# Scores in pairs, probabilities times V in threes, and a router that sums in PSUM

**Trace summary.** The page is one execution under the profiler, slowest core; times in us unless marked ns, Lnnn a source line. Parts: engine busy times, 40 slices in busy tenths (PEclk is TensorE's granted clock), DMA queues, the critical chain, the costliest instruction groups (busy, mean ns, idle before and its releaser), DMA issues.

```text
span 1039.5 us, 35428 instructions
## 1 busy us (share of the span) xinstructions
PE 887.2 (85%) x11866; PEld 616.5 (59%) x11867; DVE 769.2 (74%) x2202; ACT 652.1 (63%) x1409; POOL 593.3 (57%) x1054
## 2 busy tenths in 40 slices
PE   0669899999999889999999989877619999999995
PEld 0445566666655556555656556544308788887784
DVE  2557789899989888988898898874475666666663
ACT  0326788778877778787778777764625445444441
POOL 5564678788777777777877785422431223223322
PEclk9957999999999999999999999985558999999998
DMA  3274655756666657666666756537142222222220
GB/s 80 58 96 101 110 102 120 139 111 111 136 114 118 115 118 120 116 117 132 110 115 123 136 111 102 130 75 212 55 140 76 75 92 92 79 86 93 83 82 9
DMA packets 157317, 108.85 MB, mean 105 GB/s; under 512 B 17652, under 2 KB 146790, under 8 KB 157174
## 3 DMA queue, kind: packets, MB, share of 16 engines
q1 hardware_dynamic: 141554, 79.94, 39.9%
q0 software_dynamic: 9504, 19.68, 6.1%
q10 hardware_dynamic: 6116, 7.36, 2.5%
HBM read 59.91 MB, written 47.20 MB: 103 GB/s over the span
## 4 chain that ended last, share of the span: by engine, by line
PE 59%; DVE 21%; issue 10%; DMA 3%; POOL 3%; ACT 2%; SPq 1%; ACTq 0%; DVEq 0%; POOLq 0%
PE s_bank L770 7%; PE o_bank L794 7%; PE misc L707 6%; PE s_bank L832 6%; DVE nm L1136 6%; PE misc L671 5%; PE o_bank L844 5%; PE misc L844 5%; PE misc L663 4%; PE misc L723 4%; DVE bst L1105 3%; PE t_bank L832 3%; PE misc L832 3%; DVE qkl L1266 2%; PE misc L693 2%
## 5 line engine op out<-in xcount | busy, mean ns | idle before, releaser
L914 ACT ACTIVATE probs<-t_bank 128x512 f32<-128x512 f32 x384 | 228.0, 594 | 123.4 <-PE t_bank L776 115.4
L1136 DVE TENSOR_REDUCE nm<-s_bank 128x4 f16<-128x512 f32 x384 | 260.4, 678 | 44.1 <-PE s_bank L770 33.0
L770 PE MATMUL s_bank<-Ks_all,Qs_all 48*128 48x128 f16 x1536 | 153.9, 222 | 43.0 <-DVE nm L1136 20.2
L625 POOL DMA_INDIRECT out_dram<-xn,tokens x70 | 72.8, 1040 | 188.8 <-DVE xn L1385 177.5
L776 PE MATMUL t_bank<-Qs_all,Ks_all 49*128 49x128 f16 x1536 | 165.0, 225 | 3.8 <-DMA Qs_all<-nmT 3.4
L707 PE MATMUL misc<-xT,wqkv 128*128 128x256 f16 x960 | 146.3, 288 | 14.9 <-DVE qkl L1266 11.7
L770 PEld LDWEIGHTS s_bank<-Ks_all,Qs_all 48*128 48x128 f16 x1536 | 92.6, 96 | 111.9 <-issue 56.4
L707 PEld LDWEIGHTS misc<-xT,wqkv 128*128 128x128 f16 x960 | 83.2, 102 | 59.1 <-issue 26.9
L776 PEld LDWEIGHTS t_bank<-Qs_all,Ks_all 49*128 49x128 f16 x1536 | 92.3, 96 | 7.2 <-DMA Qs_all<-nmT 3.8
L855 ACT ACTIVATE xT<-misc 128x768 f16<-128x768 f16 x50 | 40.6, 811 | 89.0 <-PE misc L663 62.5
L575 POOL DMA_INDIRECT turn<-in_L_tok_turns_dram,idx x64 | 65.2, 1019 | 34.8 <-POOL idx L570 25.1
(11 more groups left out here) (180 smaller groups left out, 2001.8 us busy)
## 6 DMA issues: line engine op xcount, KB each, us to landing
Qs_all<-qk_dram SPq DMA_DIRECT2D x192, 96.0 KB
Ks_all<-qk_dram SPq DMA_DIRECT2D x192, 96.0 KB
row<-routed SPq DMA_DIRECT2D x35, 400.0 KB, 3.1
qk_dram<-qkh SPq DMA_DIRECT2D x32, 256.0 KB
qk_dram<-qkl SPq DMA_DIRECT2D x32, 256.0 KB
qk_dram<-qkh SPq DMA_DIRECT2D x32, 128.0 KB, 1.9
qk_dram<-qkl SPq DMA_DIRECT2D x32, 128.0 KB, 2.7
hb<-in_L_ffn_W_dram ACTq DMA_DIRECT2D x1, 2304.0 KB, 22.1
```

The lines of the kernel that those rows point to most:

```text
L770: mm = pe.matmul(s_bank[k % 2][:, i * P:i * P + P], Qs[at.par(off)][rows, p, n], Ks[at.par(off)][rows, p, n], start=True, stop=True)
L914: nc.scalar.activation(probs[k % 4][:, :], t_bank[k % TBANKS][:, :], ACT.Exp, scale=SCALE)\
L1136: V.tensor_reduce(nm[at.par(off)][:, b, k % 2, 4 * (cc // 2):4 * (cc // 2) + 4], s_bank[k % 2][:, :].rearrange("n (i m) -> n i m", i=4), A ...
```

**Starting point.**

| what | us |
|---|---|
| median of 3 runs | 1042.95 (1042.22 to 1043.16) |
| the profiled execution, its own time | 1041.22 |
| its span in the trace | 1039.5 |
| PE busy | 887.2 (85%) |
| DVE busy | 769.2 (74%) |
| ACT busy | 652.1 (63%) |
| POOL busy | 593.3 (57%) |

**Task.**

```python
attn1 = softmax(einsum('bhnd,bhmd->bhnm', q1, k1) * scale)
attn2 = softmax(einsum('bhnd,bhmd->bhnm', q2, k2) * scale)
out = einsum('bhnm,bhmd->bhnd', attn1 - lam * attn2, v1)
...
gate_logits = einsum('bte,en->btn', x, Wg) + bg
top = argmax(gate_logits, axis=-1)
h = gelu(einsum('bte,neh->nbth', x, W1) + b1, approximate=False)
y = einsum('nbth,nhe->nbte', h, W2) + b2
out = y of the expert that top names
```

**Change tried.** The loop of TensorE goes by pairs of slots: the scores of chunks k and k+1 come together, alternating between the two halves of the array and the two `s_bank`s, and behind them the turned scores of a pair of chunks into two `t_bank`s. Probabilities times V are done three chunks at a time (`weighted`), at four slots of the step, with six `probs` buffers in place of four. The second turned bank is taken from the tasks, which have three banks instead of four; GL and RK may lie beside KP and F2 in the same bank. The gate's bias enters PSUM by one matmul of a row of ones with three 16-bit parts of the bias, the count of earlier tokens by two matmuls with ones on the counts kept in `taken`, and the plan of slots is drawn anew for all engines (the slots of many tasks move by one to three). Left out of the diff below are those plans, the set-up of the bias parts, `claim` and the waits that name other semaphores.

```diff
-TBANKS, OBANKS = 1, 1
-LAG_S, LAG_T, LAG_PV = 6, 17, 19
+LAG_S, LAG_T = 6, 18
+PROBS = 6
...
+PV_PLAN = {0: (10, -1), 1: (0, -2), 2: (4, -2), 3: (6, -2)}
...
-MISC = 4
-BANK_OF = {"F1": 1, "NM0": 3, "NM1": 3, "F6": 0, "RK": 1, "KT": 2, "KO1": 3, "F2": 1, "KO2": 2, "KG": 0, "KP": 3, "V": 1,
-           "F3": 0, "KO3": 2, "GL": 3, "F4": 0, "F5": 2, "KO0": 3}
+MISC = 3
+BANK_OF = {"F1": 1, "KO0": 2, "NM0": 0, "F2": 1, "RK": 1, "F6": 2, "KO1": 0, "KT": 1, "KG": 2, "V": 0, "KO2": 1, "NM1": 0,
+           "F3": 2, "KO3": 0, "KP": 2, "GL": 2, "F4": 1, "F5": 0}
+BESIDE = {"RK": "F2", "GL": "KP"}
+ASIDE = GB * D
...
-        probs = [sb(f"probs{c}", [P, 512], F32) for c in range(4)]
+        probs = [sb(f"probs{c}", [P, 512], F32) for c in range(PROBS)]
...
-        t_bank = [bank(f"t_bank{c}") for c in range(TBANKS)]
-        o_bank = [bank(f"o_bank{c}") for c in range(OBANKS)]
+        t_bank = [bank(f"t_bank{c}") for c in range(2)]
+        o_bank = bank("o_bank")
-        u_bank, y_bank = s_bank + t_bank + misc[2:3], o_bank + misc[3:4]
+        u_bank, y_bank = s_bank + t_bank, [o_bank, misc[2]]
...
                     transposes3(m16, row[at.par(off)][:, :, 0:D].bitcast(F16), S["kg_ready"])
                 elif name == "GL":
                     ge(pe, S["gT_set"], at.val(off, 1, 1))
-                    tokens_by(m, gT, wgs, EXPERTS, S["gl_ready"])
+                    pe.matmul(m[:, 0:GB * EXPERTS], one_row[:, :], mid(bg16[:, :], GB), start=True, stop=False)
+                    for b in range(GB):
+                        for i, (k, r, part) in enumerate(TERMS):
+                            mm = pe.matmul(m[:, b * EXPERTS:b * EXPERTS + EXPERTS], gT[:, k, b * P:b * P + P],
+                                           wgs[:, r, part], start=False, stop=b == GB - 1 and i == len(TERMS) - 1)
+                    mm.then_inc(S["gl_ready"], 1)
                 elif name == "RK":
                     ge(pe, S["chosen_set"], at.val(off, 1, 1))
                     E = EXPERTS
-                    both = chosen[:, :, :].rearrange("n b e -> n (b e)")
-                    pe.matmul(m[:, 0:GB * E], earlier[:, :], both, start=True, stop=True)
-                    pe.matmul(m[:, GB * E:2 * GB * E], ones16[:, :], both, start=True, stop=True)\
+                    t = taken[at.par(off, 2)]
+                    both = t[:, 1:1 + GB, :].rearrange("n b e -> n (b e)")
+                    ge(pe, S["taken_set"], at.val(off, 1, 1))
+                    pe.matmul(m[:, 0:GB * E], earlier[:, :], both, start=True, stop=False)
+                    pe.matmul(m[:, 0:GB * E], ones16[:, :], mid(t[:, 0, :], GB), start=False, stop=False)
+                    pe.matmul(m[:, E:GB * E], ones16[:, :], t[:, 1, :], start=False, stop=True)\
                         .then_inc(S["rk_ready"], 1)
             def step(at):
-                    pe.wait_ge(S["setup_dve"], 1)
-                for slot in range(SLOTS):
+                for slot in range(0, SLOTS, 2):
                     off, k = chunk_of(slot, LAG_S)
-                    off_t, k_t = chunk_of(slot, LAG_T)
-                    scores, turned = at.active(off), at.active(off_t)
-                    if scores:
+                    if at.active(off):
                         if k == 0:
                             ge(pe, ops_in[at.par(off)], at.turned(off, 12 * 16))
-                        ge(pe, S["s_used"], at.val(off, NCH, k - 1))
-                    if turned:
-                        if k_t % CH == 0:
-                            ge(pe, nm_in[k_t // CH][at.par(off_t)], at.turned(off_t, 32))
-                        ge(pe, S["p_ready"], at.val(off_t, NCH, k_t + 1 - TBANKS))
-                    for i in range(4):
-                        if scores:
-                            rows, p, n = head_of(k, i, HD * 3)
-                            mm = pe.matmul(s_bank[k % 2][:, i * P:i * P + P], Qs[at.par(off)][rows, p, n],
-                                           Ks[at.par(off)][rows, p, n], start=True, stop=True)
-                            if i == 3:
-                                mm.then_inc(S["s_ready"], 1)
-                        if turned:
-                            rows, p, n = head_of(k_t, i, HD * 3 + 1)
-                            mm = pe.matmul(t_bank[k_t % TBANKS][:, i * P:i * P + P], Ks[at.par(off_t)][rows, p, n],
-                                           Qs[at.par(off_t)][rows, p, n], start=True, stop=True)
-                            if i == 3:
-                                mm.then_inc(S["t_ready"], 1)
-                    off, k = chunk_of(slot, LAG_PV)
+                        ge(pe, S["s_used"], at.val(off, NCH, k))
+                        for i in range(4):
+                            for a in range(2):
+                                rows, p, n = head_of(k + a, i, HD * 3)
+                                mm = pe.matmul(s_bank[a][:, i * P:i * P + P], Qs[at.par(off)][rows, p, n],
+                                               Ks[at.par(off)][rows, p, n], start=True, stop=True)
+                                if i == 3:
+                                    mm.then_inc(S["s_ready"], 1)
+                    off, k = chunk_of(slot, LAG_T)
                     if at.active(off):
-                        c, b, cc = at.par(off), k // CH, k % CH
-                        w = k // 3
-                        if k == 0:
-                            ge(pe, S["v_set"], at.val(off, 1, 1))
-                        if cc == 3:
-                            ge(pe, S["vl_set"], at.val(off, GB, b + 1))
-                        if k % 3 == 0:
-                            ge(pe, S["o_set"], at.val(off, 4, w + 1 - OBANKS))
-                        ge(pe, S["p_ready"], at.val(off, NCH, k + 1))
-                        for j in range(4):
-                            head = (4 * cc + j) % HEADS
-                            mm = pe.matmul(o_bank[w % OBANKS][32 * j:32 * j + HD + 1, (cc % 3) * P:(cc % 3) * P + P],
-                                           (Vx if w % 2 == 0 else Vl)[c][:, b, head, :], probs[k % 4][:, j * P:j * P + P],
-                                           start=True, stop=True)
-                        mm.then_inc(S["pv_done"], 1)
+                        if k % CH == 0:
+                            ge(pe, nm_in[k // CH][at.par(off)], at.turned(off, 32))
+                        ge(pe, S["p_ready"], at.val(off, NCH, k))
+                        for i in range(4):
+                            for a in range(2):
+                                rows, p, n = head_of(k + a, i, HD * 3 + 1)
+                                mm = pe.matmul(t_bank[a][:, i * P:i * P + P], Ks[at.par(off)][rows, p, n],
+                                               Qs[at.par(off)][rows, p, n], start=True, stop=True)
+                                if i == 3:
+                                    mm.then_inc(S["t_ready"], 1)
+                    for w in range(4):
+                        if PV_PLAN[w][0] == slot and at.active(PV_PLAN[w][1]):
+                            weighted(at, w, PV_PLAN[w][1])
                     for name in PE_TASKS:
-                        if PE_PLAN[name][0] == slot:
+                        if slot <= PE_PLAN[name][0] < slot + 2:
                             task(at, name)
+            def weighted(at, w, off):
+                c, b = at.par(off), w // 2
+                if w == 0:
+                    if at.const + off == 0:
+                        pe.wait_ge(S["setup_dve"], 1)
+                    ge(pe, S["v_set"], at.val(off, 1, 1))
+                if w % 2 == 1:
+                    ge(pe, S["vl_set"], at.val(off, GB, b + 1))
+                ge(pe, S["o_set"], at.val(off, 4, w))
+                for k in range(3 * w, 3 * w + 3):
+                    ge(pe, S["p_ready"], at.val(off, NCH, k + 1))
+                    for j in range(4):
+                        head = (4 * (k % CH) + j) % HEADS
+                        mm = pe.matmul(o_bank[32 * j:32 * j + HD + 1, (k % 3) * P:(k % 3) * P + P],
+                                       (Vx if w % 2 == 0 else Vl)[c][:, b, head, :], probs[k % PROBS][:, j * P:j * P + P],
+                                       start=True, stop=True)
+                    mm.then_inc(S["pv_done"], 1)
             over_steps(pe, step)
+            pe.wait_ge(S["taken_set"], NG + 1)
+            pe.matmul(misc[0][:, 0:EXPERTS], ones16[:, :], taken[NG % 2][:, 0, :], start=True, stop=True)\
+                .then_inc(S["total_ready"], 1)
             pe.wait_ge(S["table_set"], 2)
...
-                        ge(act, S["pv_done"], at.val(off, NCH, k - 3))
-                        nc.scalar.activation(probs[k % 4][:, :], t_bank[k % TBANKS][:, :], ACT.Exp, scale=SCALE)\
+                        ge(act, S["pv_done"], at.val(off, NCH, k + 1 - PROBS))
+                        nc.scalar.activation(probs[k % PROBS][:, :], t_bank[k % 2][:, :], ACT.Exp, scale=SCALE)\
                             .then_inc(S["p_ready"], 1)
...
```

(104 more changed lines are left out.)

58 lines of the change are left out of this document (36 added, 22 removed), and 15 rows, old and new, of tables (DVE_PLAN, PE_PLAN, READ_BY).

**Forecast.** TensorE and VectorE were both taken as near full, the slower setting the step. From 1.5 us less on TensorE and 0.65 on VectorE it forecast 0.9 us a step less, 25 us over 28 full steps: 1018 us, range 990 to 1046.

**After the run.** Change in run time: +2.8%.

The changed kernel takes 1070.04 us (median of 4 runs, 1069.05 to 1077.23) against 1042.59 us of the kernel before on the same chip: ratio 1.0278, 95% interval 1.0239 to 1.0318. It is slower by 27 us. The profiled execution has a span of 1067.3 us at a mean granted clock of 0.93, against 1039.5 us and 0.934.

A forecast was written before the change was run, and what follows sets the result against it.

The forecast's parts named there:

- TensorE has about 1.5 us a step less to do: Tower, TensorE: 0.9 us less for scores, as much for probabilities times V, 0.1 to 0.2 us more for added matmuls.
- VectorE 0.65 us less: Tower, VectorE: five small operations of each step go and one reduction comes, about 0.65 us a step less.
- Both being near full, the slower of the two sets the step [...] I expect its waits to stay, or to shrink a little: Tower step: VectorE's floor falls from 18.1 to 17.5 us, its waits stay or shrink a little; 0.9 us a step less.
- The way to the other side: Tower: VectorE dry at pairs, three-bank tasks waiting; step grows 0.3 us, kernel 1051 us; slower by over 0.2%: chance 0.20.
- its first half: Tower scores: a pair needs both banks read, so VectorE may run dry; 0.3 us more for each of six pairs.
- The second half: Tower tasks: with three banks they may wait more often for their reader; no size of its own given.
- the expert stage keeps its time: Expert stage, some 250 us: it keeps its four and two banks and its time.

**Why the prediction was wrong.**

The main cause of the measured outcome: under the new plan of slots and the map of three task banks the engines stand more for one another than they work less. TensorE's waits went from 1.7 to 4.3 us a step while its work fell by 1.4. Results are handed on in a chain that comes round in 21.3 us, where the step before took 20.3. In the changed kernel that chain runs through VectorE's scaling of the embedding (1.75 us for two operations, 0.73 before), its row maxima, TensorE's scores, ScalarE's reading of a task bank and the tasks that wait for it; GpSimd has 2% of it.

That the plan and the bank map lose the time, and not the pairs, the threes or the router's matmuls in themselves, was shown by a kernel that keeps all of these. With the banks of two tasks exchanged and TensorE's clock held up by filler matmuls it took 1055.9 us, and its chain ran through the slot numbers of the router, which VectorE makes late, and through GpSimd's list behind them (30% of the chain; GpSimd stands 29.2 us of 400 for the slot numbers, 8.2 before the change). With the slot numbers made one slot earlier besides, it took 1031.5 us, with a median full step of 20.24 us and about half of them at 20.1, a ratio of 0.9907 to the kernel before. No single edit did it: moving the scaling alone left the step at 21.08, filling most of TensorE's wait before that task at 21.30, and exchanging the banks at 21.1 where the clock was full. So several loops of nearly the same length lie side by side, and each is ready to hold the step. The slot numbers were not made earlier in the changed kernel by itself; since GpSimd is hardly in its chain, they can count there, as far as the chain shows, mainly through GpSimd's late wide operations, which fall upon the scaling. In the kernel where they were made earlier the scaling became short again by the same edit (VectorE busy 17.4 us a step in place of 18.5), so the two were not separated. Which entries of the plan would have to move there, and which would suffice, stays open.

The second cause is the clock. The changed kernel's idle time lies in pieces of 0.9 to 1.4 us, and the granted clock falls to half behind some of them, with about 1.3 us lost in such a step: a mean clock of 0.97 in two stretches where it had been 1.00 and 0.99. By the step lengths that is 0.5 us a step above the median, 0.3 before, so by estimate some 5 of the 28 us. With 0.7 us of needless transposes a step ahead of one of the waits the clock was 0.99, the full step 21.30, and the time 1063.2 us, 7 less, in intervals that meet. How much the clock can do was seen when two tasks exchanged banks and the standing came together in one piece of two us: clock 0.86 and 0.85, 1096.7 us, and back to 1055.9 with thirty useless matmuls in the gap.

Point by point:

- "TensorE has about 1.5 us a step less to do": right. It fell from 18.8 to 17.4 us. Pairs gave 1.0 us of it, seen by undoing them alone (18.4), as against 0.9 forecast; the threes, forecast at as much, are left with 0.4 by the difference of 18.4 and 18.8, with the added matmuls of the router inside. They were not tried alone.
- "VectorE 0.65 us less": the router's part of the change alone gave 0.8 us a step (18.1 to 17.3). In the changed kernel the scaling of the embedding ate about 1 us, at 874 ns each in place of 408, and VectorE ended at 18.0, not at 17.5. The forecast took durations as fixed and did not look at what GpSimd would be doing at the time.
- The step of the prediction that failed is "Both being near full, the slower of the two sets the step [...] I expect its waits to stay, or to shrink a little". The waits meant are VectorE's. They were to stay at 2.3 us or shrink, so that 17.5 us of work and 2.0 of waits gave 19.5; measured are 18.0 and 3.7, together 21.7. Busy time is a floor of the step and no forecast of it. The plan was redrawn for every engine, and what was at stake was the waits, whose growth the sum put at nothing without following them. Even where VectorE did get lighter, with the router's part of the change alone, nothing came of it (1040.1 us, ratio 0.9995): TensorE, at 18.8 of 20.4 us, held that step.
- The way to the other side that the forecast named was pairs that need both score banks and tasks with three banks. Its direction was right, its time, 1051 us, too small, and its first half was not borne out: with the scores issued chunk by chunk again, in the plan drawn for pairs, the kernel stayed at 1072.3 us, and with the row maxima of a pair taken together TensorE's wait for them fell from 37.3 to 2.4 us of 400 and the time did not fall. The second half was seen (16.4 us before one task, until another's bank was read), but removing that wait alone made the kernel 27 us slower, through the clock.
- That the expert stage keeps its time held: it starts 29 us later than before (its first matmul at 810.3 us, 781.3 before), and the end comes 28 us later.

**What to carry to other kernels.**

When a change redraws an in-order plan on several engines that are each three quarters busy or more, don't sum busy time only: follow the chain of waits once around, from an operation to the same one a step later, and compare its length with the step (here through the scaling of the embedding, row maxima, scores and task banks; with two banks exchanged, through slot numbers, scatter, gather, embedding and statistics). A long wait of an engine that is not in that chain, as GpSimd's 28.3 us of 400 here, is not what holds the step. A wait that is taken away alone may change almost nothing, because the next loop is 0.2 us behind, and may even cost, if it gathers TensorE's idle time into one piece behind which its clock falls. So mend links together, look at the granted clock in each trial, and test for the clock by putting useless matmuls into the gap.

**What the runs showed of the hardware.**

- More work made a kernel faster: thirty matmuls of 128 columns a step, 1.7 us of TensorE's time, brought 1096.7 us down to 1055.9, the granted clock from 0.86 to 0.97 and 1.00 in two stretches. The fall came behind 1.24 and 0.73 us busy of 2 in one kernel, 1.28 and 1.09 in another.
- A VectorE operation with two inputs from SBUF took 874 ns in place of 408 while GpSimd ran 128x128 and 128x256 operations on SBUF. Beside GpSimd's 128x2 operations it kept its 408. GpSimd's own two operations took 0.43 and 0.80 us beside it and 0.45 and 0.81 without it.
